# Routing of the next-to-last token group moved ahead at the seam between attention and experts; eight more constant products

## The chip, the cores and the metric

One core of one Trainium2 chip. The time is that of one execution of the kernel in device microseconds (us), lower is better; the figure of a kernel is the median of its runs. The core has TensorE (PE; its weight loads are PEld), VectorE (DVE), ScalarE (ACT), GpSimd (POOL) and SyncE (SP), each with a queue of its own that it works off in order; they wait for each other by semaphores.

## The reference

A decoder layer on 64 sequences of 128 tokens of width 128. Each of its three parts ends in a layer norm of the sum with its input.

```python
x = _layernorm(x + _L0_attn_ref(x, Wq, Wk, Wv))                 # causal self-attention, one head
x = _layernorm(x + _L0_xattn_ref(x, ctx_768, mask, ...))        # cross-attention, 16 heads of 64, 120 keys and a null key
x = _layernorm(x + _L0_ffn_ref(x, Wg, W1, W2))                  # 8 experts, each token to its best 2
```

The last part routes: `logits = x @ Wg.T`, the best two of 8 experts of each token, gates by a softmax over the two. Each (token, expert) pair gets a place in its expert's batch by its rank among all earlier tokens that chose that expert (`cumsum` of one-hots), and falls away from rank 2560 on. Each expert computes `(gelu(x W1a) * (x W1b)) W2`.

## The kernel before

Sequences go in 16 groups of four (GB = 4, NG = 16). The body of a group is written once per engine as `group(g)` and has four steps, k = 0 to 3, one sequence each; groups 2 to 14 run as a hardware loop, groups 0, 1 and 15 are written out. The order of the work within an engine is the order written out by hand; nothing is planned by a tool. The steps are skewed: while step k makes scores of sequence c, the probabilities of the sequence before it are turned and weighed, and the one before that gets its output product (`combine`, eight 128x128 products with Wout) and its statistics.

A sequence's cross-attention in two halves of 8 heads: TensorE makes scores into ps_scores (`mask_scores`, `score`); VectorE takes the maximum and subtracts it (`shift`, L940, L943); ScalarE takes the exponential (`exp_half`, L700); VectorE sums it (`sum_probs`, L950, L952); GpSimd multiplies by the reciprocal of the sum (`norm_probs`, L528, reads P and rec, both in SBUF, writes P); TensorE turns the probabilities (`turn_probs`), ScalarE keeps them as PT (`keep_PT`), TensorE weighs the values (`weigh`), ScalarE keeps OT. After `combine`, VectorE takes `out_stats` (L1008, L1010, L1012), GpSimd a reciprocal root (`rsqrt`, L498, L499), VectorE `out_residual` (L1023, L1026, L1028).

The routing of a group runs one group behind. When its normalised rows x2 are there (`out_apply`), TensorE turns them (`turn_x2`) and multiplies them with Wg (`gate_logits`, in step 3 of the next group, into the bank F of ps_work), ScalarE copies the logits, VectorE picks the best two (`route_top2`: first pick j = 0, second pick j = 1, then `picked` and the difference `dlt`). TensorE counts ranks by products of `picked` with constant triangles (`rank`), ScalarE takes the exponential of dlt (`keep_ex`) and lays the rows out (`routed`), VectorE reads the ranks (`route_ranks`) and makes slots and gates (`route_slots`, which waits for the exponential, the ranks and the rows). GpSimd then scatters: two indirect DMAs for each of the four sequences of the group (`scatter`, L534) into routed_rows in HBM.

In the loop the routing of group g - 1 ends in step 0 of group g + 1. For group 14 there is no such step: it ends behind the loop, in the seam, beside the last sequence's attention. The routing of group 15 follows in two parts (three sequences, then the last one). When all scatters have landed, SP loads the first rows and the experts' stage begins with TensorE turning them (L1199) and, once the high and the low part (xgT_hi, xgT_lo) are there, with 12 products of 512 columns per tile of 512 rows (`up`). In the seam TensorE runs constant products of no use to the result (`spin(n)`, L1473, 128x128 with 512 columns in bf16) between its few small products: 2, 8, 5, 2, 14, and 50 behind the last rank product.

## Time and profile before

| | |
|---|---|
| time, median of 3 runs | 1260.02 us (1259.63 to 1261.81) |
| the profiled execution: its time | 1261.44 us |
| its span, first to last instruction | 1259.5 us |
| mean granted TensorE clock (share of 2.4 GHz) | 0.969 |
| busy: TensorE products | 1160.2 us, 92% of the span |
| TensorE weight loads | 978.6 us, 78% |
| VectorE | 950.6 us, 75% |
| ScalarE | 714.6 us, 57% |
| GpSimd | 735.3 us, 58% |

The time is taken around the execution, the span from its first to its last instruction. All times of day below are microseconds from the span's start. Busy shares are over the whole span; attention ends near 956, the seam lasts until about 987, the experts' stage until about 1215, and then come the sums of the results and the last norm. A line number is that of the kernel before; L652 is ScalarE's copy helper, L1199 the helper for turning, L1203 to L1205 the one for split products. In the timeline a row is a run of like instructions with start, length, engine, line, output and inputs, and, in brackets, how long the engine sat idle before it and what released it.

### The profile page before, as it was taken

The page shows a single profiled execution, that of the slowest core. Times are in us where ns is not written, and L with a number is a line of the kernel's source. Part 1 is how long each engine was busy: PE and PEld are TensorE (multiplying, and loading weights), DVE is VectorE, ACT ScalarE, POOL GpSimd, SP SyncE. Part 2 cuts the span into 40 slices and gives each one's busy share as a digit, 9 for nine tenths or more (in the row PEclk, how much of TensorE's full clock was granted, in tenths as well). Part 3 has the DMA queues.
Part 4 walks back from the last instruction along what each step waited for, and adds up shares of the span by engine and source line. Part 5 has one row for each costly group of instructions (what it writes and reads, how often), then busy time and mean ns, then how long its engine had stood idle before and what let it go on. Part 6 is the DMA issues. An engine that isn't in the chain of part 4 may idle for free.

```text
span 1259.5 us, 28595 instructions
## 1 busy us (share of the span) xinstructions
PE 1160.2 (92%) x9872; PEld 978.6 (78%) x9872; DVE 950.6 (75%) x2200; ACT 714.6 (57%) x1134; POOL 735.3 (58%) x818
## 2 busy tenths in 40 slices
PE   6999999999999999999999999999997799999910
PEld 4788888888888888888888888888874588888810
DVE  3678787878788787878787877878786277777647
ACT  4666666676666666666666666666653133333316
POOL 4334474747464665646474656556566277777755
PEclk8999999999999999999999999999998899999965
DMA  7660210101010000101010101000001223332348
GB/s 231 233 182 26 74 40 15 39 17 35 15 33 25 23 27 21 38 10 44 11 41 13 35 17 31 25 23 21 5 22 35 66 82 106 90 92 81 94 138 279
DMA packets 62187, 76.62 MB, mean 61 GB/s; under 512 B 8538, under 2 KB 44387, under 8 KB 62144
## 3 DMA queue, kind: packets, MB, share of 16 engines
q1 hardware_dynamic: 52928, 59.06, 15.3%
q0 software_dynamic: 9216, 17.01, 4.1%
q8 instruction: 25, 0.41, 0.1%
q14 instruction: 18, 0.15, 0.0%
HBM read 35.73 MB, written 42.39 MB: 62 GB/s over the span
## 4 chain that ended last, share of the span: by engine, by line
PE 64%; DVE 13%; issue 10%; POOL 6%; DMA 3%; ACT 2%; POOLq 0%; SPq 0%; DVEq 0%; ACTq 0%
PE ps_work L1315 9%; PE ps_turned L1199 8%; PE ps_values L1301 8%; PE ps_scores L1287 6%; POOL result_rows L624 5%; PE ps_values L1203 3%; PE ps_work L1203 3%; PE ps_values L1205 3%; PE ps_values L1204 3%; PE ps_turned L1203 2%; PE ps_work L1204 2%; PE ps_work L1205 2%; PE ps_scores L1282 2%; PE ps_turned L1204 2%; PE ps_turned L1205 2%
## 5 line engine op out<-in xcount | busy, mean ns | idle before, releaser
L528 POOL TENSOR_TENSOR P<-P,rec 128x968 f32<-128x968 f32 x128 | 231.1, 1806 | 172.2 <-DVE rec L952 171.1
L940 DVE TENSOR_REDUCE top<-ps_scores 128x8 f32<-128x968 f32 x128 | 147.8, 1155 | 76.1 <-PE ps_scores L1287 72.8
L624 POOL DMA_INDIRECT result_rows<-kT,qT x160 | 158.3, 989 | 72.8 <-issue 47.8
L700 ACT ACTIVATE P<-shifted,rn 128x968 f32<-128x968 f32 x128 | 140.8, 1100 | 85.8 <-DVE shifted L943 85.6
L534 POOL DMA_INDIRECT routed_rows<-routed,slot x120 | 124.5, 1038 | 89.0 <-DVE slot L999 55.7
L950 DVE TENSOR_REDUCE total<-P 128x8 f32<-128x968 f32 x128 | 148.0, 1156 | 30.4 <-ACT P L700 26.9
L943 DVE TENSOR_TENSOR shifted<-ps_scores,top 128x968 f32<-128x968 f32 x128 | 149.3, 1166 | 5.5
L1301 PE MATMUL ps_values<-PT,V 121*64 121x128 f32 x2048 | 143.4, 280 | 5.7 <-ACT PT L652 5.5
L1199 PE MATMUL ps_turned<-ident,P 128*121 128x128 f32 x1024 | 143.8, 283 | 1.9 <-POOL P L528 1.8
L652 ACT ACTIVATE PT<-ps_turned 121x1024 f32<-121x1024 f32 x128 | 130.3, 1018 | 19.6 <-PE ps_turned L1199 16.2
L1199 PEld LDWEIGHTS ps_turned<-ident,P 128*121 128x121 f32 x1024 | 121.6, 183 | 22.7 <-issue 18.3
L1287 PEld LDWEIGHTS ps_scores<-kT,qT 64*128 64x128 f32 x2048 | 135.5, 188 | 2.1
L1287 PE MATMUL ps_scores<-kT,qT 64*128 64x121 f32 x2048 | 134.2, 270 | 0.0
L1301 PEld LDWEIGHTS ps_values<-PT,V 121*64 121x64 f32 x2048 | 108.8, 136 | 29.7 <-issue 10.2
L1315 PEld LDWEIGHTS ps_work<-wout_sb,OT 128*128 128x128 f32 x1024 | 124.1, 191 | 6.1 <-ACT OT L652 0.4
L1315 PE MATMUL ps_work<-wout_sb,OT 128*128 128x128 f32 x1024 | 124.7, 275 | 0.3 <-ACT OT L652 0.3
L652 ACT ACTIVATE V<-ps_values 120x1024 f32<-120x1024 f32 x64 | 65.6, 1025 | 76.0 <-PE ps_values L1205 76.0
L652 ACT ACTIVATE OT<-ps_values 128x512 f32<-128x512 f32 x128 | 75.1, 587 | 48.0 <-PE ps_values L1301 47.9
L825 ACT ACTIVATE qT<-ps_values 128x1024 f32<-128x1024 f32 x40 | 41.1, 1028 | 99.6 <-PE ps_values L1205 99.6
L498 POOL TENSOR_SCALAR lne_o<-mv_o 128x1 f32<-128x1 f32 x64 | 14.9, 233 | 133.1 <-DVE mv_o L1010 133.1
L1544 PE MATMUL ps_scores<-w_e,kT 128*128 128x128 f32 x640 | 77.9, 275 | 0.9 <-DVE kT L1140 0.9
L1140 DVE TENSOR_TENSOR kT<-qT,ps_work 128x1024 f32<-128x1024 f32 x40 | 48.8, 1221 | 35.9 <-PE ps_work L1205 35.8
(235 smaller groups left out, 2422.8 us busy)
## 6 DMA issues: line engine op xcount, KB each, us to landing
routed_rows<-unused SPq DMA_DIRECT2D x20, 524.0 KB, 6.6
qT<-routed_rows SPq DMA_DIRECT2D x40, 262.0 KB, 2.7
qT<-result_rows SPq DMA_DIRECT2D x16, 512.0 KB, 5.0
xT<-in_xT_dram SPq DMA_DIRECT2D x16, 256.0 KB, 2.6
x_raw<-in_x_dram SPq DMA_DIRECT2D x16, 256.0 KB, 2.8
result_rows<-zeros SPq DMA_DIRECT2D x8, 512.0 KB, 6.5
result_rows<-x SPq DMA_DIRECT2D x16, 256.0 KB, 2.3
out_dram<-P SPq DMA_DIRECT2D x16, 256.0 KB, 3.5
```

Of the source, the lines that this page charges most:

```text
L528: pool.tensor_tensor(part, part, rec[half][:].unsqueeze(2).broadcast_to([T, HH, KEYS]), ALU.mult).then_inc(s["probs_normed"], 1)
L534: pool.indirect_dma_start(out=xs_d, out_offset=bass.IndirectOffsetOnAxis(ap=(slot if rows is routed else slot_last)[:, j, b:b + 1], axis=0 ...
L624: pool.indirect_dma_start(out=ys_d, out_offset=bass.IndirectOffsetOnAxis(ap=xg[u % RING][:, r, D:D + 1].bitcast(I32), axis=0), in_=yg[u % ...
L652: return nc.scalar.activation(dst, src, ACT.Copy, **kw)
L700: nc.scalar.activation(P[k % 2][:, HH * half:HH * (half + 1), :].rearrange("p h j -> p (h j)"), shifted[half][:].rearrange("p b h j -> p ( ...
L940: chain.link(v.tensor_reduce(top[:], scores, AX_X, ALU.max))
L943: v.tensor_tensor(shifted[half][:], scores, top[:].unsqueeze(3).broadcast_to([T, 2, HB, KEYS]), ALU.subtract).then_inc(s["shifted_done"], 1)
L950: chain.link(v.tensor_reduce(total[half][:], part, AX_X, ALU.add))
L1199: return nc.tensor.transpose(dst, src, ident[:rows, :rows])
L1287: last = mm(ps_s[:, b, KEYS * i:KEYS * (i + 1)], qT[E * b:E * (b + 1), HB * half + i, k, :], kT[E * b:E * (b + 1), HB * half + i, k, :], s ...
L1301: last = mm(ps_v[E * (i % 2):E * (i % 2 + 1), half, T * (i // 2):T * (i // 2 + 1)], V[par][:, HH * half + i, :], PT[:, HB * (i % 2) + i // ...
L1315: last = mm(ps_w[:, W, 0:D], OT[:, j, :], wout_sb[:, j, :], start=(j == 0), stop=(j == 7))
```

## The change

TensorE: in group 15, `gate_logits` (logits of group 14) goes from behind the scores of the first half in step 3 to the very head of step 3, ahead of `turn_probs`; its wait for the ranks of group 13 goes with it. `rank` for group 14 goes from behind the last `weigh` to ahead of the wait for PT in front of it. The last `spin` has 58 products in place of 50.

ScalarE: in group 15 the copy of the logits goes from the head of step 3 into step 2, behind the copy of x2T and ahead of the second exponential. Behind the last group, `keep_ex` of group 14 and the last `keep_PT` go ahead of the two copies into routed.

VectorE: the first pick of group 14 goes from behind the last group to the head of step 3 of group 15, ahead of `sum_probs`; the second pick, with picked and dlt, from behind `out_stats` to ahead of it. No instruction is added or taken away but the eight products; GpSimd's and SP's queues keep theirs. Groups 0 to 14 keep their order.

```diff
@@ -724,9 +724,8 @@
                         act.wait_ge(s["act_chain"], g + 1)
                         if isinstance(g, int) and g == 0:
                             keep_kq(0, range(HP + HB, H), first_bank)
-                    if k == 3 and routes(g):
-                        act.wait_ge(s["logits_done"], g)
-                        copy(logits[:].rearrange("p b e -> p (b e)"), ps_w[:, F, 0:GB * X]).then_inc(s["logits_kept"], 1)
+                    if k == 3 and routes(g) and more(g):
+                        keep_logits(g)
                     if p:
                         keep_PT(cnt, 0)
                     if c:
@@ -754,6 +753,8 @@
                         turn_x1(g + 1)
                     if k == 3 and more(g):
                         keep_kq(g + 1, range(0, 4))
+                    if k == 2 and not more(g):
+                        keep_logits(g)
                     if c and not (k == 3 and more(g)):
                         exp_half(cnt, k, 1)
                     if p:
@@ -766,6 +767,11 @@
                     if k == 3 and routes(g) and more(g):
                         keep_ex(g)
 
+            def keep_logits(g):
+
+                act.wait_ge(s["logits_done"], g)
+                copy(logits[:].rearrange("p b e -> p (b e)"), ps_w[:, F, 0:GB * X]).then_inc(s["logits_kept"], 1)
+
             def keep_ex(g, of=every):
 
                 act.wait_ge(s["dlt_done"], g)
@@ -777,13 +783,13 @@
             last_half = 2 * GB * NG
             keep_PT(last_half, 0)
             keep_OT(last_half, 0)
+            keep_ex(NG - 1)
+            keep_PT(last_half, 1)
             act.wait_ge(s["x2_done"], NG - 1)
             act.wait_ge(s["scattered"], 32 * GB * (NG - 2))
             copy(routed[:, 0, :, 0:D], x2[:])
             copy(routed[:, 1, :, 0:D], x2[:]).then_inc(s["rows_laid"], 1)
-            keep_PT(last_half, 1)
             keep_OT(last_half, 1)
-            keep_ex(NG - 1)
 
             def keep_route(count, of, x2T_from, logits_from):
 
@@ -1046,6 +1052,8 @@
                 for k in range(GB):
                     c, p, q = live(g, k)
                     cnt = 2 * GB * g + 2 * k
+                    if k == 3 and not more(g):
+                        route_top2(g, every, (0,))
                     if p:
                         sum_probs(cnt, (k + 1) % 2, 1)
                     if k == 3 and more(g):
@@ -1089,8 +1097,8 @@
 
 
             sum_probs(2 * GB * NG, (B - 1) % 2, 1)
+            route_top2(NG - 1, every, (1,))
             out_stats(NG, 0)
-            route_top2(NG - 1)
             out_residual(NG, 0)
             route_ranks(NG - 1)
             route_slots(NG - 1)
@@ -1339,6 +1347,10 @@
                     cnt = 2 * GB * g + 2 * k
                     done = GB * g + k
 
+                    if k == 3 and not more(g):
+                        pe.wait_ge(s["x2T_kept"], g)
+                        pe.wait_ge(s["rank_read"], g - 1)
+                        gate_logits(g)
                     if p:
                         pe.wait_ge(s["probs_normed"], cnt - 1)
                         wait(pe, s["PT_kept"], cnt - 2)
@@ -1358,13 +1370,9 @@
                     if k == 0 and places(g):
                         rank(g - 1)
 
-                    if k == 3 and routes(g):
+                    if k == 3 and routes(g) and more(g):
                         pe.wait_ge(s["x2T_kept"], g)
-
-                        if more(g):
-                            pe.wait_ge(s["r1_done"], g + 2)
-                        elif places(g):
-                            pe.wait_ge(s["rank_read"], g - 1)
+                        pe.wait_ge(s["r1_done"], g + 2)
                         gate_logits(g)
                     if p or q:
                         wait(pe, s["OT_kept"], cnt - 2)
@@ -1460,9 +1468,9 @@
             weigh((B - 1) % 2, 0, 0, HH)
             pe.wait_ge(s["probs_normed"], last_half)
             turn_probs((B - 1) % 2, 1)
+            rank(NG - 1)
             pe.wait_ge(s["PT_kept"], last_half)
             weigh((B - 1) % 2, 1, 0, HH)
-            rank(NG - 1)
             pe.wait_ge(s["OT_kept"], last_half)
             pe.wait_ge(s["out_centred"], B - 1)
             combine()
@@ -1505,7 +1513,7 @@
             spin(14)
             pe.wait_ge(s["picked_done"], NG + 1)
             mm(ps_v[:, 0, 0:X], before[:], picked[:, GB - 1, :], start=True, stop=True).then_inc(s["rank_done"], 1)
-            spin(50)
+            spin(58)
 
 
             def load_count(i, u):
```

## Rows read from the trace of the kernel before

**Rows 1.** Chain of waits that ended last, 949 to 987 us: start, us, what.

```profile
950.42 1.14 ACT routed L652 x2
951.56 0.92 ACT PT L652
...
957.37 1.09 POOL routed_rows L534
958.45 2.94 issue
...
981.47 2.29 DMA routed_rows<-kT,slot_last
983.78 2.64 DMA qT<-routed_rows
```

**Rows 2.** Timeline, all engines, step 3 of group 15: start, us, engine, line.

```profile
932.60 0.60 ACT L652 ACTIVATE x2T<-ps_work 128x512 f32<-128x512 f32 x1 [0.76 <-PE ps_work L1199]
...
933.68 1.13 PE L1199 MATMUL ps_turned<-ident,P 128*121 128x128 f32 x8
...
934.96 1.10 ACT L700 ACTIVATE P<-shifted,rn 128x968 f32<-128x968 f32 x1 [1.77 <-DVE shifted L943]
...
936.10 1.16 DVE L950 TENSOR_REDUCE total<-P 128x8 f32<-128x968 f32 x1 [1.17 <-ACT P L700]
936.14 0.54 POOL L576 COPY x_late<-x 128x384 f32<-128x384 f32 x1
...
936.18 1.06 PE L1309 MATMUL ps_work<-wgT,x2T 128*128 128x8 f32 x8
```

**Rows 3.** Line 1023 on VectorE: ns min/median/max, first and last start.

```profile
L1023 DVE SCALAR_TENSOR_TENSOR r<-centred,rs_o,x_late x48: 310/312/1452, 75.4 to 963.6; 128x128 f32<-128x128 f32 x48
```

**Rows 4.** Timeline, VectorE and GpSimd, one group of the loop.

```profile
888.39 1.80 POOL L528 TENSOR_TENSOR P<-P,rec 128x968 f32<-128x968 f32 x1 [1.45 <-DVE rec L952]
...
889.10 1.25 DVE L1023 SCALAR_TENSOR_TENSOR r<-centred,rs_o,x_late 128x128 f32<-128x128 f32 x1
```

**Rows 5.** Timeline, all engines, behind the last group.

```profile
947.54 0.20 DVE L952 RECIPROCAL rec<-total 128x8 f32<-128x8 f32 x1
947.93 1.80 POOL L528 TENSOR_TENSOR P<-P,rec 128x968 f32<-128x968 f32 x1 [0.52 <-DVE rec L952]
...
948.89 0.30 DVE L1008 BATCH_NORM_STATS2 st_o<-ps_work 128x6 f32<-128x128 f32 x1 [1.15 <-PE ps_work L1315]
...
950.22 0.18 DVE L961 TENSOR_REDUCE m<-logits 128x4 f32<-128x32 f32 x1
...
951.58 0.19 DVE L961 TENSOR_REDUCE m<-L 128x4 f32<-128x32 f32 x1
...
952.88 0.34 DVE L1023 SCALAR_TENSOR_TENSOR r<-centred,rs_o,x_late 128x128 f32<-128x128 f32 x1
...
953.71 0.18 DVE L1028 BATCH_NORM_AGGREGATE mv<-st_o 128x2 f32<-128x6 f32 x1 [0.15 <-DVE st_o L1026]
...
954.10 0.19 DVE L977 TENSOR_TENSOR pos<-ps_work,taken 128x32 f32<-128x32 f32 x1 [0.21 <-PE ps_work L1332]
...
956.34 0.16 DVE L999 SCALAR_TENSOR_TENSOR slot<-over,slot_f 128x8 int32<-128x8 f32 x1
```

**Rows 6.** Busy time by stretch: PE, PEld, DVE, ACT, POOL, granted clock, DMA share.

```profile
988.77:993.60 4.83, 4.83 (x12) 3.76 (x12) 0.00 (x0) 1.02 (x1) 0.00 (x0) 0.50 0.08 29
...
997.15:999.90 2.75, 2.75 (x15) 2.28 (x14) 1.83 (x5) 1.03 (x1) 0.00 (x0) 1.00 0.00 0
```

**Rows 7.** Timeline, TensorE, the constant products (line 1473).

```profile
959.50 3.57 PE L1473 MATMUL ps_values<-before,ones_b 128*128 128x512 bf16 x8
...
972.75 10.95 PE L1473 MATMUL ps_values<-before,ones_b 128*128 128x512 bf16 x50
```

**Rows 8.** TensorE's waits, 980 to 1215 us: us in total, times, longest.

```profile
PE ps_turned L1199 <- DMA qT<-routed_rows: 7.4, 12, 2.8
PE ps_values L1203 <- DVE xgT_lo L1114: 3.0, 2, 1.5
```

## The prediction

> **What bounds the kernel now.** I read the chain of waits first, then the timelines of the last attention step and of the seam behind it, then busy time and granted clock by stretch. The seam is the stretch in which attention is over and the experts have not begun. In the chain it hangs on GpSimd: from 957.37 us it issues 16 indirect scatters (8 for group 14, 8 for group 15) nearly back to back, the last at 981.47; 2.29 us later the rows have landed, SP's load takes 2.64, and TensorE starts the experts near 986.4 [rows 1]. So the seam's length is the start of the first scatter plus a fixed sum. The reader is to see three things.
>
> First, what releases the first scatter: group 14's slots, whose last write starts at 956.34 [rows 5]. Before them in the chain stand ScalarE's two copies of the routed rows (1.14), which hold up the copy PT, and PT holds up the last products [rows 1].
>
> Second, inside the scatters is a hole of 2.94 us called issue, between the first and the second [rows 1]. The trace names nothing for it.
>
> Third, the constant products end at 972.75 + 10.95 = 983.70, so TensorE idles 2.7 us before the first transposes, and the granted clock is then 0.50 (1.2 GHz) through the first expert tile: its 12 products are issued over 4.83 us, while the next tile's, at 1.00 (2.4 GHz), fit in 2.75 [rows 6, 7]. With the tail of the last product the chain gives 5.3 against 2.8: 2.5 us are lost to the clock.
>
> From there to the end of the experts TensorE waits for loads only 11 times more, under 5 us in all (7.4 with the 2.8 in the seam) [rows 8], so a microsecond won ahead of the first tile should reach the end.
>
> **Step 3 of the last group.** The gate products leave 936.18, where they take 1.06 [rows 2], for the head of the step. Their operand x2T is kept at 932.60 + 0.60 = 933.20, and TensorE is free near 933.5, just before the transposes at 933.68. They delay these to about 934.45. But the scores behind the transposes waited for VectorE until 934.99 and now start near 935.5, and then nothing stands between scores and the values' projection: 0.5 lost, 0.9 back, so 0.4 sooner from there. ScalarE's copy of the logits (0.2) falls into its idle time before 934.96 [rows 2]; nothing is queued behind it that could go sooner.
>
> VectorE's first pick is six instructions, 951.58 - 950.22 = 1.36 us [rows 5]. It sits ahead of the sums, which today wait 1.17 us for ScalarE and start at 936.10 [rows 2]. It starts near 934.95, so 0.2 sticks out. That lies inside what the shorter TensorE queue returns, since VectorE waits for the output products later in the step. I take 0.3 us sooner for all that leaves the step. The bounds are 0.4 sooner (TensorE's sum in full) and 0.2 later (the pick's overhang and no return).
>
> **The second pick.** It moves from behind out_stats, where it and the first took 952.88 - 950.22 = 2.66, to right behind the last sum. Seven instructions, 1.30 us [rows 5], would seem to lie in the 1.15 us for which VectorE waits for the output product at 948.89. But GpSimd's last normalisation of the probabilities starts at 947.93 and lasts 1.80 [rows 5], over the same time. What happens then the loop shows: GpSimd's normalisation starts at 888.39; VectorE's L1023, which reads two SBUF tensors and has a median of 312 ns, starts at 889.10 and takes 1.25, until just past GpSimd's end. The maximum of that line is 1452 ns; 15 of its 48 instructions are stretched like this [rows 3, 4].
>
> So I count it held. Five of the seven instructions read two SBUF tensors. The first of them starts at about 947.54 + 0.12 + 0.22 = 947.88, just ahead of GpSimd, and costs GpSimd up to 0.17; the next is held until the normalisation ends. With the 0.3 from step 3: normalisation ends 949.6, the held instruction 949.7, four more bring the end of the pick to 950.4. Out_stats starts at 950.35 in place of 948.89. Centring, GpSimd's root and the residual follow as before: L1023 at 952.05 in place of 952.88, its aggregate at 952.9 in place of 953.71 [rows 5].
>
> The Trainium skill ("SBUF — State Buffer", SBUF: two separate sides) says that a VectorE instruction with two SBUF inputs and a GpSimd instruction that reads SBUF exclude each other for the whole instruction, whichever starts first. By that rule the second pick is held, and the trace agrees (1.25 us against 0.31). Without it the pick would end at 948.7 and the slots would hang on ScalarE's rows alone, 1.6 us sooner than now.
>
> **Ranks, copies, slots.** Rank products (14, some 0.45 us) now follow the transposes at once, 950.8 to 951.25, inside TensorE's wait for PT; picked is there at 950.4. ScalarE does exp (0.2), then PT at 950.9 to 951.9 and only then the routed rows, until 952.95. PT is 0.6 sooner and with it the last output product. The slots need rows and ranks: at 952.95 both are there. So route_ranks starts right behind the aggregate, 953.1 in place of 954.10: it no longer waits for the ranks. Everything from there keeps its spacing: slots, first scatter, x2 of group 15, its picks. Forecast for the first scatter: 956.4, **1.0 us sooner**. Bounds: 0.4 (nothing from step 3, rank wait as before) to 1.6 (no hold).
>
> The scatters of group 15 are queued behind those of group 14, and the slots of its first three token groups are ready well before GpSimd comes to them, so the whole row moves by that 1.0. The hole of 2.94 I let move with it. The skill ("Runtime: NRT & Kernel Launch", Instruction fetch mechanics) says that instructions are fetched in blocks in sequence; GpSimd's code is unchanged, so a stall of that kind would keep its place in the code. No row here shows that the hole is one.
>
> **Eight more constant products.** 50 take 10.95, 0.219 each [rows 7]; 58 take 12.7. Starting 1.0 sooner, at 971.75, they end at 984.45, and the transposes start at 985.4. So they cost nothing while the load is on its way: 1.0 us of cover. TensorE's idle time falls from 2.7 to 1.0, followed by the four transposes and a second wait, which stays. What this does to the clock no row shows. The bounds are 0 (it falls as before) and 2.5 (it stays). Between short idle times and small products the seam shows a slow stretch too: from 959.50, 8 constant products took 3.57, 0.446 each [rows 7]. So a fall can still come with the second wait (1.5 us, for xgT_lo, rows 8), over a shorter stretch. I take 1.6.
>
> **Sum.** 1.0 + 1.6 = 2.6. The profiled execution took 1261.44 (span 1259.5, 1.9 around it), 1.4 above the median of the runs shown; by the sum it would take 1258.8. Against the median of 1260.02: **1257.4**.
>
> **Rivals.**
> 1. The clock falls again in the first tile: only the path is left, 1.0 sooner, 1259.0. For it: the second wait of 1.5 us is untouched [rows 8]. Against: idle time before it is down by 1.7.
> 2. Nothing arrives: the hole in GpSimd's row ends at a fixed time (961.60), not at a fixed instruction, or the pick ahead of the sums meets GpSimd's copy at 936.14 [rows 2] and is held there until 936.7, which takes step 3's gain and more. The first scatters gain nothing: 1260.0 if the clock falls too.
> 3. The hole closes, since the first scatter comes at another moment: the load is ready 3.9 sooner, but now the constant products hold TensorE until 984.45. It gains 2.0 and up to 2.5 of clock: 1255.5.
> 4. Slower: the constant products become the bound. At the lower clock each takes 0.446 in place of 0.219, 0.227 more. The cover of 1.0 is gone after 5 such products, and 9 eat the path's gain as well. From 20 on it is slower than before by over 0.2% if the clock gives nothing back, from 31 on if the first tile runs at the full clock; all 58 would end 13.2 late, 1260.0 + 13.2 - 1.0 - 1.0 = 1271. For it: TensorE is without work from 963.07 until group 15's picks are there. Against: 14 constant products stand ahead of the 58, and the 50 took 0.219 each [rows 7].
> 5. No hold of the second pick: 0.6 sooner than the forecast, 1256.8. The rows speak against it.
>
> **How the numbers follow.** 0.2% is 2.5 us, about what a measurement of this kernel can tell from no change. Chances: forecast with the clock mostly kept 0.47 (1256.5 to 1258.3 on its own), rival 1 0.26, rival 2 0.10, rival 3 0.06, rival 4 0.05, rival 5 0.06. The forecast lies at the edge of 0.2% (1257.5): some six in ten of it, rivals 3 and 5, and a little of rival 1 give faster 0.43; slower is rival 4 and a little of 2, 0.07; the rest 0.50 is within. The range goes from rival 3 to a little above rival 2: 1255.0 to 1260.4.
>
> **What would show it.** Scores of step 3 near 935.5, projection before 936.9, the sums at 936.3. A pick instruction of 1.5 us or more beside GpSimd's last normalisation, out_stats at 950.35, route_ranks with no wait. First scatter at 956.4, a hole behind it, the last near 980.5. 58 products in 12.7, idle time of 1.0 behind them. Of the first tile: granted clock 1.00 for most of it. I would be wrong if out_stats starts before 949.5, if the load starts later than 983.4, or if the first tile's 12 products still take 5 us.

## The result, and the profile after

The changed kernel takes 1259.18 us (median of 12 runs, 1255.98 to 1261.20), the kernel before 1260.59 (12 runs, 1259.56 to 1263.02). The ratio is 0.9983, 95% interval [0.9975, 0.9990]: 2.1 us less (1.3 to 3.2). That lies inside the 0.2% that I called no change; the forecast was 2.6 us. The profiled execution took 1259.79 with a span of 1257.8, against 1261.44 and 1259.5 before.

The two spans differ by 1.7 us, and it would be natural to look for them in the changed stretch. They are not there. GpSimd's first copy of `sel` in group 1, where both kernels have the same code, starts at 75.27 us in the new trace and at 76.67 in the old one. ScalarE's copy of x2T in group 15 starts at 931.18 in place of 932.60 [rows 2]. So 1.42 us were already there at the last instruction that the change leaves alone. It moves from run to run: between 931.0 and 933.0 in the experiments below that change nothing ahead of it. All positions below are therefore told from x2T; "in before's clock" means 1.42 added.

Step 3 of group 15 (timeline, all engines; start, us, engine, line, operation):

```profile
932.10 1.06 PE L1317 MATMUL ps_work<-wgT,x2T 128*128 128x8 f32 x8
...
933.44 0.17 DVE L967 TENSOR_REDUCE m<-logits 128x4 f32<-128x32 f32 x1
...
934.06 0.38 PE L1290 MATMUL ps_scores<-mask_b,sel 64*128 64x484 bf16 x2
...
934.68 0.19 DVE L973 SCALAR_TENSOR_TENSOR L<-oh,logits 128x32 f32<-128x32 f32 x1
934.74 0.53 POOL L576 COPY x_late<-x 128x384 f32<-128x384 f32 x1
934.91 1.16 DVE L956 TENSOR_REDUCE total<-P 128x8 f32<-128x968 f32 x1
...
935.25 0.50 PE L1211 MATMUL ps_values<-wv_hi,ctxT_hi 96*120 96x512 f32 x1
```

In before's clock the gate starts at 933.52, the scores at 935.48, the projection at 936.67 and the sums at 936.33, 0.23 later than in [rows 2]. The pick ends at 934.87; GpSimd's copy starts 0.06 after the start of the pick's last instruction (L973) and doesn't hold it: it takes 0.19.

Behind the last group (timeline, all engines):

```profile
946.26 1.80 POOL L528 TENSOR_TENSOR P<-P,rec 128x968 f32<-128x968 f32 x1 [0.62 <-DVE rec L958]
946.38 1.72 DVE L969 TENSOR_TENSOR eq<-eq,rev 128x32 f32<-128x32 f32 x1
...
948.14 0.19 DVE L970 TENSOR_REDUCE r<-eq 128x4 f32<-128x32 f32 x1
...
948.77 0.29 DVE L1014 BATCH_NORM_STATS2 st_o<-ps_work 128x6 f32<-128x128 f32 x1
...
950.20 1.14 ACT L652 ACTIVATE routed<-x 128x512 f32<-128x512 f32 x2
...
951.33 0.18 DVE L1034 BATCH_NORM_AGGREGATE mv<-st_o 128x2 f32<-128x6 f32 x1 [0.15 <-DVE st_o L1032]
951.43 0.16 DVE L983 TENSOR_TENSOR pos<-ps_work,taken 128x32 f32<-128x32 f32 x1
...
954.66 1.09 POOL L534 DMA_INDIRECT routed_rows<-routed,slot  x1 [1.53 <-DVE slot L1005]
...
958.90 0.99 POOL L534 DMA_INDIRECT routed_rows<-routed,slot  x1 [3.15 <-issue]
```

L969 is the pick's third instruction; the same operation took 0.19 at 933.87. Here it stands for 1.72 us, to 948.10, and the normalisation ends at 948.06. The ranks (L983) carry no wait, where [rows 5] had 0.21. The first scatter comes 954.66 - 931.18 = 23.48 behind x2T, before 957.37 - 932.60 = 24.77: **1.29 us sooner**. The hole stands behind it as before.

The seam's end (chain of waits; start, us, what):

```profile
978.73 3.46 DMA routed_rows<-kT,slot_last
982.19 0.02 issue
982.21 2.75 DMA qT<-routed_rows
...
987.16 0.77 PE ps_values L1211
987.93 0.43 PE ps_values L1212
...
992.19 0.44 PE ps_work L1213
```

TensorE's products around it (timeline), and its busy time and granted clock over the 12 products of the first tile and of the next (windows, as [rows 6]):

```profile
971.25 12.68 PE L1481 MATMUL ps_values<-before,ones_b 128*128 128x512 bf16 x58
985.00 0.66 PE L1207 MATMUL ps_turned<-ident,qT 128*128 128x128 f32 x4 [1.07 <-DMA qT<-routed_rows]
```

```profile
987.16:992.66 5.50, 5.50 (x14) 4.23 (x15) 0.00 (x1) 1.02 (x1) 0.00 (x0) 0.50 0.04 16
995.99:998.75 2.76, 2.76 (x14) 2.24 (x14) 1.83 (x6) 1.03 (x1) 0.00 (x0) 1.00 0.00 0
```

Two surprises. The last scatter takes 3.46 us to land where [rows 1] has 2.29: 1.17 of the 1.29 are gone. And the idle time is down to 1.07 us, but the clock of this first tile is still 0.50 (1.2 GHz). In this pair of profiles the changed stretch brings nothing: from x2T to the end of the first tile it is 61.47 us before and 61.48 after.

Yet the 12 runs are 2.1 us faster, and they list a granted clock each: the profiled one 0.969, the same as before, the other eleven 0.971 to 0.973 (mean of the 12: 0.9721). The kernel before had a mean of 0.9701 in one set of runs and 0.9699 in another. A difference of 0.0021 over 1258 us is 0.0021 x 1258 / 0.5 = 5.3 us less at the lower level, about one tile's 5.50. So the profiled execution looks like the odd one, with the clock of the tile kept in most of the others. That is an inference from a mean over the whole execution; how far it carries is told below.

### The profile page after: what moved, and what is told of

Same layout as the page of the kernel before. It is cut to its first block, busy times and chain, and to the rows that moved or that the text cites. A ratio compares the mean times of both kernels' runs of the same rounds, so it can differ in the third digit from the quotient of the medians.

```text
span 1257.8 us, 28612 instructions
## 1 busy us (share of the span) xinstructions
PE 1160.7 (92%) x9880; PEld 980.6 (78%) x9880; DVE 951.2 (76%) x2200; ACT 714.5 (57%) x1134; POOL 734.5 (58%) x818
## 4 chain that ended last, share of the span: by engine, by line
PE 69%; DVE 13%; issue 8%; POOL 5%; DMA 3%; ACT 2%; DVEq 0%; POOLq 0%; ACTq 0%; SPq 0%
PE ps_work L1323 9%; PE ps_turned L1207 8%; PE ps_values L1309 8%; PE ps_scores L1295 6%; PE ps_values L1211 4%; PE ps_work L1211 3%; POOL result_rows L624 3%; PE ps_values L1213 3%; PE ps_values L1212 3%; PE ps_scores L1552 3%; PE ps_work L1213 3%; PE ps_work L1212 3%; PE ps_turned L1211 2%; PE ps_scores L1290 2%; PE ps_turned L1212 2%
```

## The experiments

Where an expectation names a theory by a letter, four recur: C, the second wait of the seam decides the clock of the first tile (so in e12; in e4's expectation this theory is called A, and C is its opposite); D, the hole comes after a count of GpSimd's scatters; F, a fetch of TensorE's instructions that falls on the last scatter delays its landing; G, the hole comes after a number of rows scattered. Each run was compared with the kernel before on its own chip. The columns of the first table are the parts of the way from x2T of group 15 to the end of the first tile (`hid`, VectorE's copy behind its 12 products) in each profile, in us; their sum is the sixth.

| kernel | first scatter | last scatter | transposes | products | hid | sum | landing |
|---|---|---|---|---|---|---|---|
| before | 24.77 | 24.10 | 4.99 | 2.31 | 5.30 | 61.47 | 2.29 |
| changed | 23.48 | 24.07 | 6.27 | 2.16 | 5.50 | 61.48 | 3.46 |
| e1 moves only | 23.49 | 24.11 | 5.22 | 2.16 | 5.50 | 60.48 | 2.29 |
| e2 products only | 24.75 | 24.11 | 5.35 | 2.16 | 3.06 | 59.43 | 2.57 |
| e3 code shifted | 24.13 | 24.12 | 6.34 | 2.16 | 3.05 | 59.80 | 3.38 |
| e4 second wait filled | 23.50 | 24.34 | 5.70 | 2.16 | 3.04 | 58.74 | 2.90 |
| e5 second pick late | 23.35 | 24.08 | 6.33 | 2.16 | 5.50 | 61.42 | 3.52 |
| e6 rows first | 23.49 | 24.08 | 6.05 | 2.16 | 3.03 | 58.81 | 3.15 |
| e7 hole moved | 26.39 | 21.25 | 5.95 | 2.16 | 3.05 | 58.80 | 3.00 |
| e8 change again | 23.49 | 24.09 | 5.66 | 2.17 | 3.01 | 58.42 | 2.83 |
| e9 code length kept | 23.47 | 24.73 | 5.02 | 2.16 | 4.50 | 59.88 | 2.29 |
| e10 ten full scatters | 26.28 | 21.37 | 5.46 | 2.16 | 3.05 | 58.32 | 2.61 |
| e11 all together | 26.28 | 21.24 | 5.15 | 2.16 | 3.05 | 57.88 | 2.30 |
| e12 kept and filled | 23.50 | 24.52 | 5.06 | 2.17 | 3.04 | 58.29 | 2.31 |

| kernel | median us (runs) | before, beside it | ratio, 95% interval | mean clock |
|---|---|---|---|---|
| e1 | 1259.41 (11) | 1261.04 | 0.9992 [0.9983, 1.0001] | 0.9697 |
| e2 | 1258.65 (11) | 1261.04 | 0.9986 [0.9977, 0.9995] | 0.9723 |
| e3 | 1258.46 (11) | 1261.04 | 0.9979 [0.9970, 0.9988] | 0.9717 |
| e4 | 1257.90 (11) | 1261.04 | 0.9978 [0.9969, 0.9987] | 0.9729 |
| e5 | 1258.29 (9) | 1260.45 | 0.9976 [0.9966, 0.9986] | 0.9719 |
| e6 | 1258.13 (12) | 1260.45 | 0.9981 [0.9972, 0.9989] | 0.9718 |
| e7 | 1257.51 (8) | 1260.45 | 0.9974 [0.9963, 0.9984] | 0.9726 |
| e8 | 1258.19 (12) | 1260.45 | 0.9981 [0.9971, 0.9991] | 0.9720 |
| e9 | 1257.27 (6) | 1261.16 | 0.9967 [0.9955, 0.9979] | 0.9710 |
| e10 | 1259.40 (11) | 1261.16 | 0.9985 [0.9976, 0.9994] | 0.9728 |
| e11 | 1258.87 (11) | 1261.16 | 0.9983 [0.9974, 0.9992] | 0.9715 |
| e12 | 1257.79 (11) | 1260.74 | 0.9976 [0.9967, 0.9985] | 0.9712 |

**e1, the moves alone.**

```diff
-            spin(58)
+            spin(50)
```

> The change with 50 constant products at the end, as before: the moved routing alone. Theory A (the gain is the path's alone, 1.0 to 1.3 us from step 3 and the order behind the last group; the eight products give nothing because the second wait ahead of the first expert tile still brings the clock down): 1.0 to 1.4 us faster than before, first scatter 2.2 to 2.5 us behind where the change of this run's group 14 start would put the kernel before, the first tile's 12 products over about 5 us at the lower clock. Theory B (part of the gain is the clock's, won by the eight products): less than 0.7 us faster than before, and slower than the whole change by 1 us or more.

Measured: the first scatter 1.28 us sooner, the landing 2.29 us, the first tile at the low clock: 0.99 us less on the way to `hid`, and 0.9992 in time, 1.0 us. The mean clock of its 11 runs, 0.9697, is that of the kernel before. In the profile the moves are worth one microsecond of the way to `hid`. The runs give the same 1.0 us, but with an interval from 0.1 slower to 2.1 faster, so they alone don't show that it reaches the end.

**e2, the eight products alone**, in the kernel before.

```diff
-            spin(50)
+            spin(58)
```

> The kernel before with 58 constant products in place of 50 and nothing else. Theory A: no change, within 0.4 us of before; TensorE's idle time ahead of the first transposes falls from 2.8 to 1.0 us, and the clock is low in the first tile all the same. Theory B: 1 to 2.5 us faster, the first tile's products in about 2.8 us. A third outcome: now and then one, now and then the other, depending on the execution; then the median lies between and the runs scatter more widely than those of before.

Measured: first scatter at +24.75, as before; products of the first tile in 3.06 us in place of 5.30; 0.9986, 1.8 us; mean clock 0.9723. Its chain of waits:

```profile
981.55 2.57 DMA routed_rows<-kT,slot_last
...
989.06 0.47 PE ps_values L1203
989.53 0.23 PE ps_values L1204
```

The products are issued every 0.23 us, not every 0.43 as in the changed kernel's profile. So in this execution the eight products, alone, kept the clock, and the mean clock of the 11 runs is above that of the kernel before. Landing and load together take 0.36 longer than before.

**e3, sixteen more instructions on GpSimd** ahead of its first scatter of the seam (semaphore increments that do nothing).

```diff
+            for _ in range(16):
+                alone(pool)
             pool.wait_ge(s["slots_done"], NG - 1)
```

> The change with 16 semaphore increments that nothing waits for put into GpSimd's queue, just ahead of its wait for group 14's slots, where it idles. The hole of 3.15 us between the first two scatters stood at the same instruction in both kernels though the scatter itself came 2.7 us earlier. If the hole is tied to the place in GpSimd's code (a fetch of instructions), the 16 instructions shift it ahead of the wait, where GpSimd idles anyway: second scatter 0.3 us behind the first, all scatters 2.9 us earlier, and since the 58 constant products then hold TensorE until about 1.9 us after the load could have come, 1 to 2 us faster than the change. If it is tied to the first scatter itself (its descriptors, its table), the hole stays between the first two scatters at 3.15 us and the time stays within 0.4 us of the change.

Measured: the increments cost 0.65 us (+24.13). The hole stays between the first and the second scatter, with the same 3.15 us of idle time:

```profile
956.98 1.09 POOL L534 DMA_INDIRECT routed_rows<-routed,slot  x1 [2.18 <-issue]
961.22 0.99 POOL L534 DMA_INDIRECT routed_rows<-routed,slot  x1 [3.15 <-issue]
```

A stall at a fixed place in GpSimd's code would have moved by 16 instructions, so the hole is not that. In time it is 0.9979, no slower than the change: its interval is 2.3 us wide, too wide for 0.65 us. Its profile has the longest span of all (1261.9), but all of the excess lies behind `hid`: 269.3 us, where every other profile has 264.4 to 265.6. Some 2.4 us of it come in one place: eight scatters of results from 1162.38 us on take 12.7 us, where the same eight take 10.3 in e8's profile. In the chain a scatter of results lands in 4.07 us there (1161.10), and behind it 16 products take 3.06 us (1169.28) where the next 16 alike take 1.79 (1175.55). Why is open.

**e4, the second wait filled** with six constant products.

```diff
             turn_rows(0, 0)
+            spin(6)
             expert_pair(0)
```

> The change with 6 more constant products between the first four transposes of the experts and the first expert products, where TensorE waits 1.5 us for xgT_lo. Theory A (the second wait is what lets the clock fall): the granted clock stays at 1.00 through the first tile, its 12 products take 2.8 in place of 5.1 us, and the kernel is 1.5 to 2.3 us faster than the change. Theory C (the fall is decided by the idle time ahead of the transposes, the second wait is innocent): no gain, or a loss up to 0.3 us where the 6 products overrun the wait.

Measured: products of the first tile in 3.04 us, the highest mean clock of all (0.9729), 0.9978. Against the change's 0.9983 the intervals largely overlap, so the 1.5 to 2.3 us over the change are not shown; in its profile the landing took 2.90.

**e5, the second pick back behind out_stats.**

```diff
-            route_top2(NG - 1, every, (1,))
             out_stats(NG, 0)
+            route_top2(NG - 1, every, (1,))
```

> The change with the second pick put back behind out_stats; the first stays in step 3. It is then not held by GpSimd's normalisation (its stretched instruction took 1.72 us in the change). Prediction's step (the hold costs the change 0.6 us): out_stats starts 1.2 us earlier than in the change, all pick instructions take under 0.25 us, but the root and the residual follow out_stats at once while the pick runs beside the root, so the residual ends 0.3 to 0.6 us earlier and the first scatter comes 0.2 to 0.6 us sooner than in the change, measured from the copy of x2T in group 15. Rival (the early pick pays for its hold): the first scatter comes later than in the change by 0.3 us or more. The median cannot tell 0.5 us; the profile's distance can.

Measured, from its timeline:

```profile
948.62 0.19 DVE L969 TENSOR_TENSOR eq<-eq,rev 128x32 f32<-128x32 f32 x1
...
950.30 0.18 DVE L1034 BATCH_NORM_AGGREGATE mv<-st_o 128x2 f32<-128x6 f32 x1 [0.15 <-DVE st_o L1032]
...
951.89 0.17 DVE L993 TENSOR_SCALAR gate<-ex 128x4 f32<-128x4 f32 x1 [1.13 <-ACT routed L652]
```

Behind the normalisation the same instruction takes 0.19 in place of 1.72: the hold is real. VectorE reaches its aggregate 18.98 behind x2T (931.32) in place of 20.15, 1.17 sooner. But then it waits 1.13 us for ScalarE's routed rows, and the first scatter is only 0.13 sooner. In this order most of what the hold had cost is covered by ScalarE's row copies. It is not a test of the hold alone: the pick now ends later, so exp, PT and the rows come later too, and the rows are laid 20.43 behind x2T (950.61 + 1.14) where the change has 20.16. With the change's rows and e5's free VectorE the first scatter would come some 0.4 sooner than the change's, an estimate from these rows. 0.9976 and the change's 0.9983 can't be told apart.

**e6, the routed rows first on ScalarE**, then exp and PT.

```diff
+            act.wait_ge(s["x2_done"], NG - 1)
+            ... (the wait and the two copies of the routed rows)
             keep_ex(NG - 1)
             keep_PT(last_half, 1)
-            act.wait_ge(s["x2_done"], NG - 1)
-            ...
             keep_OT(last_half, 1)
```

> The change with ScalarE's order behind the last group as before: the two copies of the routed rows, then exp, then PT. In the change the slots wait for neither rows nor exp, since route_ranks follows the aggregate at once. Prediction's chain (the slots hang on VectorE's own queue): first scatter within 0.15 us of the change, PT and the last output product 0.6 us later and nobody on the path waits for them. Rival (the reorder is what brings the 1.3 us): the first scatter comes 0.5 us or more later.

Measured: first scatter at +23.49, the change's. The rows are laid at 949.64, but VectorE's aggregate still starts 20.16 behind x2T and the slots follow it. e5 frees VectorE and then waits for ScalarE; e6 frees ScalarE and then waits for VectorE. Only both together could bring the microsecond of e5's wait; that wasn't tried.

**e7, ten more scatters that write nothing** (their row index is out of bounds), nine in group 1 and one in group 15: are the places counted in scatters?

```diff
+                    if isinstance(g, int) and g == 1 and k < 2:
+                        nothing(3 - 2 * k)
                     if p:
                         norm_probs(cnt, (k + 1) % 2, 1)
+                    if isinstance(g, int) and k == 0 and g in (1, NG - 1):
+                        nothing(5 if g == 1 else 1)
```

> The change with ten more indirect scatters that write nothing (their row number is out of bounds): nine in idle time of GpSimd in group 1, one in its 6.6 us of idle time at the head of group 15. In all six profiles so far the 114th indirect DMA of GpSimd's queue starts 3.15 to 3.4 us late and the 242nd 1.8 to 2.0 us late, 128 DMAs further on, and 16 instructions put ahead did not move the hole. Theory D (the hole belongs to the count of indirect DMAs in the queue): the 114th is now the empty one at the head of group 15, the hole falls into idle time, the 16 scatters of the seam are issued within 21.2 us in place of 24.1, and the kernel is 2 to 3 us faster than the change. Rival (it belongs to the seam: the first scatter after the loop): the hole stays between the first two scatters of the seam, no gain.

Measured: the hole moved by one scatter, not by ten. It now stands ahead of the first scatter of the seam:

```profile
957.80 1.10 POOL L535 DMA_INDIRECT routed_rows<-routed,slot  x1 [4.42 <-issue]
959.21 0.99 POOL L535 DMA_INDIRECT routed_rows<-routed,slot  x1 [0.30 <-issue]
```

The first scatter comes 2.9 later, the row of 16 takes 21.25 in place of 24.1. Nothing is won. A plain count of scatters (D) is out.

**e8, the changed kernel once more**, unaltered, to see what one profile is worth.

> The changed kernel once more, for comparison within one chip and for a second profile. Theory E (three things vary from one execution to the next: the start of group 1 by 1.4 us, the landing of the last scatter by 1.2 us, the clock in the first expert tile by 2.4 us): distance from the copy of x2T in group 15 to the first scatter 23.5 us as in the first profile, the three others as they fall; mean granted clock 0.972 in most runs, against 0.970 for the kernel before.

Measured: 1258.19, 0.9981, and a profile in which the tile is fast:

```profile
978.86 2.83 DMA routed_rows<-kT,slot_last
...
981.70 2.78 DMA qT<-routed_rows
...
986.69 0.47 PE ps_values L1211
987.16 0.23 PE ps_values L1212
```

From x2T to `hid` it is 58.42 us, 3.05 less than before and 3.06 less than in the other profile of the same code. So the same kernel has both: the tile at the low clock and a landing of 3.46, or at the full clock and a landing of 2.83.

**e9, eight earlier constant products left out**, so that TensorE's code ahead of the seam's end is as long as before.

```diff
             logits_part(NG, early_three, ps_s[:, 1, :])
-            spin(8)
```

> The change without the 8 constant products behind the logits of group 15's first three sequences; the 58 at the end stay. So TensorE has as many instructions ahead of the experts as in the kernel before. In the profiles so far the two kernels with 50 products at the end have the last scatter's rows landing 2.29 us after it starts, and a 16 KB instruction fetch 8.5 us behind it; the eight profiles with 58 have the landing at 2.57 to 3.52 us, and the fetch between -0.5 and +1.0 us. Theory F (the eight products pull TensorE's fetch of instructions onto the last scatter): fetch at about +8 us, landing at 2.3 us, 0.5 to 1.2 us faster than the change in the profile's distance from last scatter to first transposes (5.0 to 5.2 in place of 5.7 to 6.3). Rival (TensorE's running products themselves slow the landing, or it varies by itself): landing 2.6 us or more though the fetch is away.

Its chain has the landing:

```profile
979.75 2.29 DMA routed_rows<-kT,slot_last
```

The profile has a queue q8 for instructions: 25 packets with 0.41 MB over the whole span, 16 KB each. The line of it in a window of half a microsecond shows where one falls. In the changed kernel, from 979.5 to 980.0 us (strip of 40 slices, then the queue's packets, MB and share):

```profile
DMA  0000000000000000000000000000090000000000
...
q8 instruction: 1, 0.02, 15.7%
```

In e9, from 988.0 to 988.5:

```profile
DMA  0900040000004000000400000400000040000000
...
q8 instruction: 1, 0.02, 12.0%
```

In the kernel before, from 990.0 to 990.5:

```profile
DMA  0000000000000000000000000000900000000000
...
q8 instruction: 1, 0.02, 12.0%
```

The slice with the 9 gives the moment: 8.9 us behind the last scatter before, 1.1 behind it in the change, and 8.3 in e9. In e1, which differs from the change by the eight products alone, it is 8.6; so it goes with the length of TensorE's code, though the view names no engine for it. Landings go with it. With the fetch 8 us or more behind, they are 2.29 to 2.31 (before, e1, e9, e11, e12); with the fetch from 0.1 us ahead of the scatter to 1.2 behind it, 2.57 to 3.52 (the nine others). Mostly they are the longer the later it falls: 2.57 at -0.1 (e2), 3.00 at 0.6 (e7), 3.15 at 0.9 (e6), 3.38 to 3.52 at 1.1 (e3, the change, e5); but 2.90 at 0.2 (e4) stands ahead of 2.61 at 0.35 (e10). e9 still runs 58 products beside the landing, so it isn't the running products that lengthen it.

The scatter's own packets (queue q0) show what is late. Between 1.9 and 3.0 us behind the last scatter the kernel before (983.37 to 984.47) and e9 (981.65 to 982.75) have no packet at all. The changed kernel, from 980.63 to 981.73, has two:

```profile
DMA  0000000000000000090000000000000000000000
...
q0 software_dynamic: 2, 0.00, 2.9%
```

The slice with the 9 is that from 981.10 to 981.12. The fetch starts at 979.87 and takes 15.7% of 16 engines' 0.5 us, which is 1.26, so it ends at 981.13. A packet of the scatter starts just as the fetch ends. The scatter of results that landed late in e3 (4.07) has a fetch as well: the packet starts at 1162.63, 1.5 behind its issue.

In e9 the transposes are again 5.02 behind the last scatter. Its row of scatters took 0.6 longer (24.73), and 0.44 of that is one step, from the 12th scatter to the 13th (1.72 in place of 1.28), which e12 has too (1.73); why is open. e9 measured 0.9967, the lowest ratio of all, but with 6 runs.

**e10, the ten scatters full**, 128 rows each into tensors of their own (e7's index and target replaced; result unused).

> As the run with ten empty scatters, but the ten write 128 rows each into tensors that nobody reads. The ten empty ones moved the hole by exactly one scatter of the seam, so neither code place (16 instructions moved nothing) nor the count of scatters alone sets it. Theory G (it comes each time the queue has taken a fixed amount of rows, and an empty scatter counts for about a tenth of a full one): ten full ones move it by nine or ten places, onto the scatter in the idle time at the head of group 15; the seam's 16 scatters take 21.2 us, the first comes 23.5 us behind the copy of x2T, and the path from there to the transposes is 2.9 us shorter than in the change. Rival (anything else that ten scatters shift a little): the hole stays within one place of where it is, no gain over the change.

Measured: the hole is where e7 had it (4.42 us of idle time ahead of the first scatter), so full and empty scatters count alike and the number of rows (G) is out too. x2T comes at 934.39, 1.4 us behind the latest of the kernels that change nothing ahead of it, which eats part of what its shorter way of 58.32 wins: 0.9985.

**e11, everything together**: e10, e9's removal, four constant products less ahead of the last ranks, and the second wait filled.

```diff
-            spin(14)
+            spin(10)
...
             turn_rows(0, 0)
+            spin(6)
```

> The change with all three findings: the hole moved into idle time by ten full scatters aside, the second wait ahead of the experts filled with 6 constant products, and TensorE's code ahead of the experts not longer than before (the 8 products behind the first logits gone, 10 in place of 14 ahead of the last rank product). If the three prices add up (2.9, up to 2.4 in the cold executions, 0.3 to 1.2): 3 to 5 us faster than the change, 5 to 7 us faster than the kernel before. If something behind takes the gain (the constant products still running when the rows are there, the last slots late): 1 to 3 us less than that.

Measured: the shortest way to `hid` of all (57.88), landing 2.30, but x2T at 933.84; 0.9983. The 3 to 5 us over the change that I expected did not come. The hole was not hidden, only moved: 26.28 + 21.24 is as long as the change's 23.48 + 24.07.

**e12, e9 with the second wait filled.**

> The kernel e9 (8 earlier constant products left out, 58 in the seam, so the length of TensorE's code up to the seam is that of the kernel before) with 6 constant products more behind the first four transposes, in the idle time before the first tile's low half. Theory F says that the last scatter's landing hangs on where TensorE fetches its next block of instructions: the fetch stays some 8 us behind the last scatter, the landing stays at 2.29 us, and the first transposes come 5.0 us behind the last scatter. Theory C says that the second wait of the seam decides the rest of the clock: with it filled the first tile's 12 products run at 2.4 GHz, hid comes 3.0 us behind their start where it came 4.5 us in e9's profile. Both together: 1255.8 to 1257.2 us against the kernel before at 1260.5 to 1261.1, ratio 0.996 to 0.9975. The rival: what e9 won over the other variants was the scatter of its few runs, and this kernel comes out like the changed one with its second wait filled, ratio 0.9978 to 0.9985.

Measured, from its chain of waits:

```profile
981.02 2.31 DMA routed_rows<-kT,slot_last
...
988.25 0.47 PE ps_values L1211
988.72 0.24 PE ps_values L1212
```

Both effects are there: landing 2.31 with the fetch 8 us behind, and the whole tile at the full clock. The seam is 58.29, 3.18 less than before and 1.59 less than e9's. The ratio, 0.9976, falls between the two expectations: it doesn't separate e12 from the change, and it suggests that part of e9's lead was the luck of six runs. Both e9 and e12 are faster than the kernel before; that either beats the change is not shown for e12, and for e9 only by intervals that just overlap.

## Why the prediction was right, and where it was not

**Time.** Forecast 1257.4 (1255.0 to 1260.4), measured 1259.18. As a gain, 2.6 against 2.1 (1.3 to 3.2). "Within 0.2%" had the largest chance.

**Step 3.** Right. Forecast for gate, scores, projection and sums: 933.5, near 935.5, before 936.9, 936.3. Measured in before's clock: 933.52, 935.48, 936.67, 936.33. I took 0.3 sooner for all that leaves the step; the last normalisation starts 0.25 sooner (946.26 + 1.42 against 947.93 in [rows 5]). The part of rival 2 in which GpSimd's copy holds the pick did not happen, narrowly: the pick's last instruction had started 0.06 us before the copy.

**Second pick.** Held, as forecast: 1.72 us for an instruction of 0.19. By the Trainium skill ("SBUF — State Buffer", SBUF: two separate sides), a VectorE instruction with two SBUF inputs and a GpSimd one that reads SBUF exclude each other for the whole instruction. The trace agrees here: beside the normalisation it is 1.72, and e5 shows the same instruction at 0.19 outside it. Out_stats was forecast at 950.35 and came at 950.19, the aggregate at 952.75 for 952.9, the ranks without a wait. The price in rival 5, 0.6 without the hold, no run tests by itself: e5 gave 0.13, but there exp, PT and the rows come later too; by its rows some 0.4 would be left.

**First scatter.** Forecast 1.0 sooner (0.4 to 1.6), measured 1.29, and 1.27 to 1.30 in every kernel that kept the moves and nothing else in GpSimd's way. Right, 0.3 too low.

**The hole.** It moved along with the scatters, as assumed; rivals 2 (fixed in time) and 3 (it closes) are out. My sentence beside it, that a stall of instruction fetch would keep its place in the code, was tested: e3 moved the code by 16 instructions and the hole did not follow. What makes it stays open. It comes before one certain scatter, and ten more scatters, empty or full, shift it by one.

**A fixed sum behind the last scatter.** This is the step that failed. I wrote that the seam's length is the start of the first scatter plus a fixed sum. The row of 16 was nearly fixed (24.07 to 24.12 in most, up to 24.73 in e9), the landing was not: 2.61 to 3.52 in place of 2.29 in the eight profiles with the moves, eight products more and none taken out elsewhere. I had written that I would be wrong if the load started later than 983.4. In the changed kernel's profile it starts at 982.21 + 1.42 = 983.63; in e8's, whose x2T is at 931.28, at 981.70 + 1.32 = 983.02. I costed the eight products by their time and their cover only; 16 more instructions on TensorE (a load and a product each) also move its fetch onto the scatter. e9 took eight products out elsewhere and had 2.29 again. That it is the fetch which lengthens the landing rests on this, on five landings against nine others, and on the scatter's packet that starts as the fetch ends; no view names the DMA engine that the two would share. The Trainium skill ("Runtime: NRT & Kernel Launch", Instruction fetch mechanics) calls the cost of crossing a 16 KiB boundary mostly hidden. For TensorE the trace agrees: the 58 products took 12.68 in the change and in e9 alike. But another transfer beside the packet of 16 KB took 0.3 to 1.2 us longer.

**Cover of the products.** 58 took 12.68 (forecast 12.7), but they end at 985.35 in before's clock, not 984.45, since the 14 products ahead of them took 4.35 in place of 3.21: partly at the lower clock, as [rows 7] shows for eight others. With a landing of 2.31, as in e12, 0.57 of cover is left. So the idle time of 1.07, near the forecast 1.0, is luck: the products ended 0.9 later than forecast, and the transposes came 1.0 later (986.42 for 985.4). Rival 4 was nearer than I thought, and did not happen.

**Clock.** Forecast 1.6 of 2.5. In an execution it is nearly all or nothing: 5.50 or 3.0 us for the tile (e9: 4.50, the fall ends inside it). e2 alone brought 1.8 us (0.6 to 2.9). Of the twelve profiles with 58 products nine had the tile in 3.0 us: six of nine with the second wait open, three of three with it filled. Three of three is too few to call theory C shown. The idle time ahead of the transposes doesn't sort the open nine: it was 1.04 to 1.84 in the six fast ones, and 1.07, 1.18 and 0.58 (e9) in the others. In the profiled execution the tile fell, the condition that I named as a miss ("still take 5 us"). For the other eleven there is only the listed clock. In the fourteen profiles a slow tile goes with 0.969 or 0.970 and a fast one with 0.971 to 0.973; but the kernel before lists 0.971 or more in 10 of 33 runs. So it is likely, not shown, that the tile was fast in most of the eleven. My 1.6 as a mean fits e2's 1.8, and rival 1 is what a part of the executions do.

**Sum.** By e8: 1.28 at the first scatter, 0.01 in the row, less 0.67 behind the last one, 0.14 between transposes and products, 2.29 for the clock: 3.05. By the changed kernel's own profile: 1.29 and 0.03, less 1.28, 0.15, less 0.20: nothing. The many runs lie between, at 2.1. Against the forecast's two terms (1.0 and 1.6) stand a path term 0.3 larger, a loss of 0.7 to 1.3 behind the last scatter that I did not have, and a clock term between nothing and 2.3. That the total came within 0.5 of the forecast is partly the cancelling of these.

## What to carry to other kernels

Before reading a small gain from two profiles, anchor both at the last instruction that the change can't have touched: here 1.42 us of the 1.7 came from ahead of it, and a second profile of the same code differed by 3.06 us in the changed stretch. An instruction added for cover costs code as well: look at where the engine's fetch packets fall, and take as many instructions out elsewhere if one lands on a transfer of the critical path. And before counting on a stall, look at who is ready next: the hold of 1.5 us was real, but moving the pick out of it brought 0.13, because ScalarE's rows were ready hardly earlier.

## What the runs showed of the chip that I had not expected

- An indirect scatter of 2.29 us lands in 2.57 to 3.52 when a 16 KB packet of instructions falls between 0.1 us ahead of its issue and 1.2 behind it.
- GpSimd stops for 3.15 us before one certain scatter of the 16; not fixed in time, not moved by 16 instructions, moved by one place with ten more scatters, with or without rows. The row behind it then took 21.25 in place of 24.1, and its start came 2.9 later.
- With one and the same program, the first tile's clock is 0.50 in one execution and 1.00 in another, after 1.07 us of idle time, a burst of 0.66 and a second wait of 1.5.
